# Attention and grouped normalisation over eight images: the hardware loop written out straight, on-chip copies of x and y given up, all of x loaded at the beginning

## The chip, the cores and the metric

The kernel runs on one core of a Trainium2 chip. The metric is the device time of one execution in microseconds (us); lower is better. Before the change the median of three runs is 214.68 us (214.36 to 214.85).

## What is computed

The input x holds 8 images of 128 channels by 1024 pixels (32 x 32), float32. For each image, self-attention over the pixels, with a residual:

```python
x_f = einsum('oc,bcn->bon', Wf, xf) + bf        # 16 channels
x_g = einsum('oc,bcn->bon', Wg, xf) + bg
x_h = einsum('oc,bcn->bon', Wh, xf) + bh        # 128 channels
s = einsum('bci,bcj->bij', x_f, x_g)            # 1024 x 1024 per image
beta = softmax(s, axis=-1)
y = x + gamma[0] * einsum('bci,bij->bcj', x_h, beta)
```

Then a normalisation whose groups are chosen by the data. The cosine similarity of each two channels is averaged over the images, each channel takes the channels least similar to it (4 with itself), and mean and variance come from the sums over those 4 channels:

```python
cos = einsum('bcn,bdn->cd', y_n, y_n) / B       # y_n: rows divided by their norms
_, idx = top_k(-abs(cos).T, 4)
out = gamma * (y - mean) * rsqrt(var + 1e-5) + beta
```

## The kernel before

Channels lie on the 128 partitions. The work is a software pipeline whose stage is one image b; inside a stage the loop runs over 8 tiles t of 128 score rows. On TensorE a stage interleaves, in an order written out by hand: the scores of the tile three ahead (`score`, L617), the attention product of tile t into the PSUM tensor `o_ps` (`attend`, L636; tiles 3 and 7 are split into high and low parts), the projections of the next image (`project_fg`, L606, at t = 1 and 2; `project_values`, L611, at t = 5 and 6), the transposes of the previous image's result (L645), and at the end of the stage its Gram matrix (`gram`, L651). ScalarE does the exponentials (L318), VectorE the row maxima (L404) and the residual y = x + gamma * o (`residual`, L447), GpSimd a part of the operands of the scores. Engines synchronise by semaphores alone.

There is a single `o_ps`. The first attention product of image b + 1 writes its two halves (512 columns each) only after the residual of image b has read them: `attend(..., after=b)` waits on `y_ready` ahead of each half. On TensorE the Gram matrix and one score tile lie between the last attention product of a stage and the first of the next.

The stages 0, 1, 6 and 7 are written out in every engine's program. Stages 2 to 5 are a hardware loop of two iterations with two stages in each (L215). In the loop the image's number is a register, and what is addressed with it goes through `bass.ds(b, 1)`: the image of x in `project_fg` and `residual`, the columns of `sums`, `stats` and `rnorm`.

SyncE's queue issues the transfers. In a stage it waits until the value projection of image b is done, copies image b + 1 by DMA from `x_all` to a fixed buffer `x_cur` (L233), loads image b + 2 from memory (L226), and once the residual of image b - 1 is finished copies it from the fixed buffer `y_cur` into `y_all` (L240). The value projection reads `x_cur`; the residual writes `y_cur`, and the square sums (L348) and transposes read it. The residual's waits in the kernel before:

```python
dve.wait_ge(probs_used, T * (b + 1))
if not first:
    dve.wait_ge(y_kept, 16 * b)
    dve.wait_ge(sq_ready, b)
    dve.wait_ge(yT_made, b)
```

After stage 7 come the last image's Gram matrix, the choice of the groups, the moments, the scaling of `y_all` in place, and the stores, 4.19 MB in all.

Of the kernel before, what the change touches and what calls it, by code (L numbers as in the profile page):

```python
# [52 lines left out]
def build(nc, x, wide, out):  # L53
# [7 lines left out]
    with ExitStack() as ctx:  # L61
# [10 lines left out]
        y_all = sb("y_all", [P, B, N])  # L72
        x_cur = sb("x_cur", [P, N])
        wd = sb("wd", [P, WIDE])
# [16 lines left out]
        squares = sb("squares", [P, N])  # L91
        y_cur = sb("y_cur", [P, N])
        yT = sb("yT", [P, T, 2 * P], F32R)
# [31 lines left out]
        head_in = [sem("head_in0"), sem("head_in1")]  # L125
        x_in = [sem("x_in0"), sem("x_in1")]
        table_in = sem("table_in")
        wfg_in = sem("wfg_in")
        const_in = sem("const_in")
        cur_in = sem("cur_in")  # L130
        warm_set = sem("warm_set")
# [22 lines left out]
        y_ready = sem("y_ready")  # L154
        y_kept = sem("y_kept")
        sq_ready = sem("sq_ready")
# [38 lines left out]

        def image(stack, b):
            return stack[:, bass.ds(b, 1), :].rearrange("p a n -> p (a n)")

        WHOLE = [t for t in range(T) if t not in SPLIT]
# [22 lines left out]

        @block.sync
        def _(sp):
            def load(b, par):
                sp.dma_start(x_all[:, b, :], x[b]).then_inc(x_in[par], 16)  # L226

            def stage(b, par, first=False, previous=True, turn=True, project=True, load_ahead=True, x_count=16):
# [24 lines left out]
            sp.wait_ge(stored, 16 * (B + 1))  # L253
# [43 lines left out]
        def _(act):  # L297
# [39 lines left out]

            def stage(b, par, first=False, previous=True, turn=True, project=True, load_ahead=True, x_count=16):
                for t in range(T):
# [6 lines left out]
                    if t == 0 and previous:  # L346
                        act.wait_ge(y_ready, H * b)
                        nc.scalar.activation(squares[:, :], y_cur[:, :], ACT.Square,  # L348
                                             accum_out=stats[:, bass.ds(b - 1 + B, 1)]).then_inc(sq_ready, 1)
                    if t == 1 and project:  # L350
# [21 lines left out]
            run_stages(act, stage)  # L372

# [13 lines left out]
            square(1)  # L387
            act.wait_ge(y_kept, 16 * L)

            act.wait_ge(shift_ready, 1)  # L390
# [10 lines left out]
        def _(dve):  # L401
# [36 lines left out]

            def residual(b, first):
# [15 lines left out]
            def scale_gram(b, product):  # L455


                dve.wait_ge(gram_made, b + 1)
                dve.wait_ge(rnorm_ready, b + 1)
                nc.vector.tensor_scalar(gram_high[:, :], product[:, 0:P], rnorm[:, bass.ds(b, 1)], 0.5,  # L460
                                        ALU.mult, ALU.mult).then_inc(gram_half, 1)
                dve.wait_ge(gram_half, b + 1)
                nc.vector.scalar_tensor_tensor(gram_rows[:, :], product[:, P:2 * P], rnorm[:, bass.ds(b, 1)],
                                               gram_high[:, :], ALU.mult, ALU.add).then_inc(gram_scaled, 1)

            def add_gram(b, turned):
                dve.wait_ge(gram_turned, b + 1)
                dve.wait_ge(gram_added, b + 1)
                nc.vector.scalar_tensor_tensor(half_cos[:, :], turned, rnorm[:, bass.ds(b, 1)], half_cos[:, :],
                                               ALU.mult, ALU.add).then_inc(gram_added, 1)  # L470

            def stage(b, par, first=False, previous=True, turn=True, project=True, load_ahead=True, x_count=16):
                for t in range(T):
# [12 lines left out]
                    if t == T - 1 and project:  # L486
                        residual(b, first=first)
                    if (project or t + SCALED < T) and (t + SCALED) % T in SPLIT:
# [28 lines left out]
            nc.vector.tensor_copy(ident_b[:, :], ident).then_inc(ident_ready, 1)  # L517
            run_stages(dve, stage)

# [54 lines left out]
            step(nc.vector.tensor_scalar(msc[:, :], mean[:, :], wd[:, GNG:GNG + 1], -1.0, ALU.mult, ALU.mult))  # L574
            dve.wait_ge(y_kept, 16 * L)
            for n, g in enumerate(GROUPS):
# [23 lines left out]
        def _(pe):  # L600
# [4 lines left out]
            def project_fg(b, h):  # L605
                return nc.tensor.matmul(w_ps[:, halves[h]], wd[:, WFG:WFG + P], image(x_all, b)[:, halves[h]],  # L606
                                        start=True, stop=True)
# [50 lines left out]

            def stage(b, par, first=False, previous=True, turn=True, project=True, load_ahead=True, x_count=16):
                for t in range(T):  # L660
# [12 lines left out]
                    if t == 4 and previous:  # L673
                        if project:
                            pe.wait_ge(fg_copied, H * (b + 2))
                        transposes(y_cur, w_ps, range(TH, T)).then_inc(yT_made, 1)
                    if first and t == 0:
# [4 lines left out]
                    if t == 1 and project and not first:  # L682
                        if turn:
                            pe.wait_ge(gram_scaled, b - 1)
                        pe.wait_ge(x_in[1 - par], x_count)
                        project_fg(b + 1, 0).then_inc(fg_proj, 1)
# [8 lines left out]
                    if t == 3 and previous:  # L695
                        if project:
                            pe.wait_ge(fg_copied, H * (b + 1) + 1)
                        else:
                            pe.wait_ge(gram_added, b)
                        transposes(y_cur, w_ps, range(TH))  # L700
# [36 lines left out]
            score(2, 0)  # L737
            run_stages(pe, stage)

# [56 lines left out]
```

## Time and profile before

| | |
|---|---|
| median of 3 runs | 214.68 us (214.36 to 214.85) |
| profiled execution, span from first to last instruction | 211.9 us |
| median of the runs less that span | 2.8 us |
| TensorE busy | 186.4 us, 88% of the span |
| VectorE busy | 173.7 us, 82% |
| ScalarE busy | 143.9 us, 68% |
| GpSimd busy | 34.3 us, 16% |

The profile gives no other time of the profiled execution than its span, so the runs' time outside the span is known only as the difference in the third line. A share of busy time is an average over stages that have different limits. In rows of the profile PE is TensorE, PEld its weight loads, DVE is VectorE, ACT is ScalarE, POOL is GpSimd and SP is SyncE; a q behind the name is that engine's sequencer, which handles instructions ahead of the engine. `L447` is line 447 of the kernel, `out<-in` are the tensors.

### The profile page before, as it was taken

How to read it: one execution, taken by the hardware profiler on the slowest of the kernel's cores; microseconds unless marked ns; L12 is line 12 of the kernel's file. 1: busy time of each engine (PE TensorE's matmuls, PEld its weight loads, DVE VectorE, ACT ScalarE, POOL GpSimd, SP SyncE). 2: the span in 40 equal slices, each digit the busy share in tenths (PEclk: the TensorE clock that was granted, in tenths of full speed). 3: DMA queues.
4: the chain of work that ended last, by engine and by line, in shares of the span. 5: the costliest groups of instructions: out<-in, count | busy, mean ns of one | idle time of the engine just before them, and what ended most of it. 6: DMA issues, size and time to landing. Idle time of an engine off the chain costs nothing.

```text
span 211.9 us, 2596 instructions
## 1 busy us (share of the span) xinstructions
PE 186.4 (88%) x727; PEld 115.2 (54%) x727; DVE 173.7 (82%) x317; ACT 143.9 (68%) x256; POOL 34.3 (16%) x39
## 2 busy tenths in 40 slices
PE   7669979999999999999999999999999999983100
PEld 3435546465765676466756675657465756462000
DVE  6588989979898889979797979887988898766660
ACT  2548976799379955995499658984799378740320
POOL 0200210034003400160007100520034001001400
PEclk9999999999999999999999999999999999997555
DMA  6240002500060007000520052002200020000198
GB/s 207 89 162 0 0 0 100 203 0 0 39 257 3 0 0 292 6 0 3 205 94 0 0 186 111 0 0 99 99 0 0 3 99 0 0 0 0 53 403 336
DMA packets 4904, 16.16 MB, mean 76 GB/s; under 512 B 544, under 2 KB 672, under 8 KB 4896
## 3 DMA queue, kind: packets, MB, share of 16 engines
q1 hardware_dynamic: 4320, 14.68, 18.4%
q10 hardware_dynamic: 576, 1.38, 1.7%
q8 instruction: 4, 0.07, 0.1%
q14 instruction: 4, 0.03, 0.0%
HBM read 4.52 MB, written 4.19 MB: 41 GB/s over the span
## 4 chain that ended last, share of the span: by engine, by line
PE 71%; DVE 13%; ACT 6%; issue 5%; POOL 1%; DVEq 0%; ACTq 0%; POOLq 0%
PE o_ps L636 40%; PE s_ps L617 11%; PE w_ps L611 6%; PE w_ps L606 6%; DVE nmax L404 3%; PE w_ps L651 3%; ACT probs L318 3%; PE w_ps L645 2%; PE o_ps L603 2%; DVE y_all L596 1%; DVE probs_low L418 1%; DVE g_parts L427 1%; DVE y_cur L447 1%; ACT probs_high L324 1%; DVE values L435 1%
## 5 line engine op out<-in xcount | busy, mean ns | idle before, releaser
L318 ACT ACTIVATE probs<-s_ps,nmax 128x1024 f32<-128x1024 f32 x64 | 70.9, 1108 | 40.5 <-DVE nmax L404 40.5
L636 PE MATMUL o_ps<-probs,vnorm 128*128 128x512 f32 x192 | 90.2, 594 | 0.5 <-DVE y_cur L447 0.5
L404 DVE TENSOR_REDUCE nmax<-s_ps 128x1 f32<-128x1024 f32 x64 | 77.9, 1218 | 10.2 <-PE s_ps L617 9.8
L617 PE MATMUL s_ps<-g_parts,f_parts 128*128 128x512 f32 x128 | 51.6, 485 | 4.6 <-ACT probs L318 2.3
L636 PEld LDWEIGHTS o_ps<-probs,vnorm 128*128 128x128 f32 x192 | 35.3, 189 | 28.8 <-issue 23.2
L266 POOL TENSOR_TENSOR f_parts<-fg,fg_neg 64x512 fp32r<-64x512 f32 x14 | 24.0, 1713 | 122.1 <-ACT fg_neg L311 122.1
L617 PEld LDWEIGHTS s_ps<-g_parts,f_parts 128*128 128x128 f32 x128 | 21.2, 190 | 20.7 <-issue 14.0
L418 DVE TENSOR_TENSOR probs_low<-probs,probs_high 128x1024 fp32r<-128x1024 f32 x16 | 19.5, 1221 | 1.3 <-ACT probs_high L324 1.2
L427 DVE TENSOR_TENSOR g_parts<-fg,fg_neg 64x512 fp32r<-64x512 f32 x16 | 13.9, 871 | 6.6 <-ACT fg_neg L311 6.5
L335 ACT ACTIVATE vnorm<-values,rinv 128x128 f32<-128x128 f32 x48 | 18.8, 391 | 0.0
L611 PEld LDWEIGHTS w_ps<-wd,x_cur 128*128 128x128 f32 x112 | 14.7, 192 | 6.7 <-issue 6.7
L324 ACT ACTIVATE probs_high<-probs 128x1024 fp32r<-128x1024 f32 x16 | 16.8, 1048 | 0.0
L606 PE MATMUL w_ps<-x_all,wd 128*128 128x512 f32 (+1 forms) x32 | 16.7, 615 | 0.0
L611 PE MATMUL w_ps<-wd,x_cur 128*128 128x128 f32 x112 | 14.8, 275 | 0.0
L308 ACT ACTIVATE fg<-w_ps,wd 128x512 f32<-128x512 f32 x16 | 10.8, 676 | 3.2 <-PE w_ps L606 3.2
L636 PE MATMUL o_ps<-probs_high,v_high 128*128 128x512 f32 x32 | 12.7, 398 | 0.1
L636 PE MATMUL o_ps<-probs_high,v_low 128*128 128x512 f32 x32 | 12.6, 394 | 0.0
L636 PE MATMUL o_ps<-probs_low,v_high 128*128 128x512 f32 x32 | 12.5, 391 | 0.0
L318 ACT ACTIVATION_READ_ACCUMULATOR probs<-s_ps,nmax 128x1 f32 x64 | 12.4, 194 | 0.0
L311 ACT ACTIVATE fg_neg<-fg,wd 128x512 fp32r<-128x512 f32 x16 | 11.6, 722 | 0.5
L447 DVE SCALAR_TENSOR_TENSOR y_cur<-o_ps,wd,x_all 128x512 f32<-128x512 f32 x14 | 10.0, 749 | 2.0 <-PE o_ps L636 1.7
L452 DVE TENSOR_TENSOR yT<-w_ps,yT 128x512 fp32r<-128x512 f32 x14 | 9.5, 682 | 2.1 <-ACT yT L362 2.1
(90 smaller groups left out, 165.7 us busy)
## 6 DMA issues: line engine op xcount, KB each, us to landing
x_all<-x_dram SPq DMA_DIRECT2D x7, 512.0 KB, 4.0
x_cur<-x_all SPq DMA_DIRECT2D x7, 512.0 KB, 3.2
y_all<-y_cur SPq DMA_DIRECT2D x7, 512.0 KB, 2.9
out_dram<-y_all SPq DMA_DIRECT2D x5, 512.0 KB, 5.8
out_dram<-y_all ACTq DMA_DIRECT2D x2, 512.0 KB, 4.1
x_all<-x_dram SPq DMA_DIRECT2D x2, 256.0 KB, 3.7
out_dram<-y_all SPq DMA_DIRECT2D x2, 256.0 KB, 2.2
wd<-wide_dram ACTq DMA_DIRECT2D x1, 256.0 KB, 4.3
```

The costliest lines, as they stand in the source:

```text
L266: nc.gpsimd.tensor_tensor(f_parts[b % 2][0:KP, halves[h]], fg32[0:KP, halves[h]], fg_neg[0:KP, halves[h]].bitcast(F32), ALU.add).then_inc( ...
L318: nc.scalar.activation(probs[t][:, :], s_ps[t % 2][:, :], ACT.Exp, bias=nmax[:, t:t + 1], accum_out=rsum[:, t:t + 1]).then_inc(exp_done, 1)
L324: nc.scalar.activation(probs_high[SPLIT.index(t)][:, :], probs[t][:, :], ACT.Copy).then_inc(high_ready, 1)
L335: nc.scalar.activation(vnorm[t][:, :], values[par][:, t, :], ACT.Copy, scale=rinv[:, t:t + 1]).then_inc(vn_ready, 1)
L404: nc.vector.reduce_max(nmax[:, t:t + 1], s_ps[t % 2][:, :], AX_X, negate=True).then_inc(max_ready, 1)
L418: nc.vector.tensor_tensor(probs_low[n][:, :], probs[t][:, :], probs_high[n][:, :].bitcast(F32), ALU.subtract).then_inc(low_ready, 1)
L427: nc.vector.tensor_tensor(to[0:KP, columns], fg32[rows, columns], fg_neg[rows, columns].bitcast(F32), ALU.add).then_inc(done, 1)
L447: nc.vector.scalar_tensor_tensor(y_cur[:, halves[h]], o_ps[:, halves[h]], wd[:, GAMMA:GAMMA + 1], image(x_all, b)[:, halves[h]], ALU.mult, ...
L606: return nc.tensor.matmul(w_ps[:, halves[h]], wd[:, WFG:WFG + P], image(x_all, b)[:, halves[h]], start=True, stop=True)
L611: last = nc.tensor.matmul(to[:, t * P:(t + 1) * P], source[:, t * P:(t + 1) * P], wd[:, WHT:WHT + P], start=True, stop=True)
L617: last = nc.tensor.matmul(s_ps[t % 2][:, h], f_parts[par][:, t * P:(t + 1) * P], g_parts[par][:, h], start=True, stop=True)
L636: last = nc.tensor.matmul(o_ps[:, halves[h]], weights[:, :], rows[:, halves[h]], start=(t == 0 and n == 0), stop=(t == T - 1 and n == len( ...
```

## The change

The loop is replaced by eight stages written out, on every engine. The image's number is then a constant everywhere, so `bass.ds` and `image` go. `x_cur` and `y_cur` and their DMA copies go: the value projection reads `x_all[:, b + 1]`, the residual writes `y_all[:, b]`, squares and transposes read it there. The residual loses its three waits for the fixed buffer. SyncE loads all eight images at the beginning; images 2 to 7 wait for the second load of the constants. Each image has its own semaphore.

```diff
-        def run_stages(engine, stage):
-            stage(0, 0, first=True, previous=False, turn=False)
-            stage(1, 1, turn=False)
-            with engine.Fori(0, B // 2 - 2) as i:
-                stage(2 * i + 2, 0, x_count=16 * i + 32)
-                stage(2 * i + 3, 1, x_count=16 * i + 32)
-            stage(B - 2, 0, load_ahead=False, x_count=8 * B)
-            stage(B - 1, 1, project=False)
+        def run_stages(stage):
+            for b in range(B):
+                stage(b, b % 2, first=b == 0, previous=b > 0, turn=b > 1, project=b < L)
...
-            def stage(b, par, ...):                      # SyncE
-                if project:
-                    sp.wait_ge(v_proj, H * (b + 1))
-                    sp.wait_ge(x_in[1 - par], x_count)
-                    sp.dma_start(x_cur[:, :], x_all[:, b + 1, :]).then_inc(cur_in, 16)
-                    if load_ahead:
-                        load(b + 2, par)
-                if previous:
-                    sp.wait_ge(y_ready, H * b)
-                    sp.dma_start(y_all[:, b - 1, :], y_cur[:, :]).then_inc(y_kept, 16)
             for h in range(H):
                 sp.dma_start(x_all[:, 0, halves[h]], x[0][:, halves[h]]).then_inc(head_in[h], 16)
-            load(1, 1)
-            run_stages(sp, stage)
+            for b in range(1, B):
+                if b == 2:
+                    sp.wait_ge(const_in, 16)
+                sp.dma_start(x_all[:, b, :], x[b]).then_inc(x_in[b], 16)
...
-                if not first:
-                    dve.wait_ge(y_kept, 16 * b)
-                    dve.wait_ge(sq_ready, b)
-                    dve.wait_ge(yT_made, b)
                 for h in range(H):
-                    nc.vector.scalar_tensor_tensor(y_cur[:, halves[h]], o_ps[:, halves[h]], wd[:, GAMMA:GAMMA + 1],
-                                                   image(x_all, b)[:, halves[h]], ALU.mult, ALU.add,
-                                                   accum_out=sums[:, h, bass.ds(b, 1)]).then_inc(y_ready, 1)
+                    nc.vector.scalar_tensor_tensor(y_all[:, b, halves[h]], o_ps[:, halves[h]], wd[:, GAMMA:GAMMA + 1],
+                                                   x_all[:, b, halves[h]], ALU.mult, ALU.add,
+                                                   accum_out=sums[:, h, b:b + 1]).then_inc(y_ready, 1)
...
-                        pe.wait_ge(cur_in, 16 * (b + 1))
-                        project_values(x_cur, w_ps, t - 5)
+                        project_values(x_all[:, b + 1, :], w_ps, t - 5)
```

The waits for `y_kept` ahead of the final scaling, on ScalarE and VectorE, go as well.

## Rows read from the trace of the kernel before

**Rows 1.** Busy time by stretch: window, length, busy us (instructions), granted clock, DMA share, GB/s.

```profile
59.20:81.40 22.20, 22.20 (x91) 14.14 (x90) 19.24 (x34) 17.34 (x32) 4.33 (x4) 1.00 0.20 73
...
170.00:188.00 18.00, 17.94 (x68) 10.65 (x67) 14.97 (x30) 12.30 (x23) 1.00 (x2) 1.00 0.07 29
```

**Rows 2.** The chain in the start: a row maximum, and the last scores before TensorE fills.

```profile
12.40 1.14 DVE nmax L404
...
28.18 0.70 PE s_ps L617 x2
```

**Rows 3.** The chain that ended last, at the stages' boundaries: start us, us, what.

```profile
58.27 0.95 PE w_ps L651 x8
59.22 0.46 PE s_ps L617 x2
59.68 1.72 PE o_ps L636 x4
...
81.90 1.83 PE o_ps L636 x4
...
104.23 1.75 PE o_ps L636 x4
...
126.46 1.83 PE o_ps L636 x4
...
148.79 1.81 PE o_ps L636 x4
```

**Rows 4.** Timeline around the residual of image 1: start us, us, instruction.

```profile
57.88 0.39 PE L636 MATMUL o_ps<-probs_low,v_high 128*128 128x512 f32 x1
...
58.31 0.75 DVE L447 SCALAR_TENSOR_TENSOR y_cur<-o_ps,wd,x_all 128x512 f32<-128x512 f32 x1
```

**Rows 5.** Timeline around the residual of image 2, the first in the loop.

```profile
80.10 0.39 PE L636 MATMUL o_ps<-probs_low,v_high 128*128 128x512 f32 x1
...
80.87 0.75 DVE L447 SCALAR_TENSOR_TENSOR y_cur<-o_ps,wd,x_all 128x512 f32<-128x512 f32 x1 [0.43 <-PE o_ps L636]
...
81.55 0.09 DVE L447 DVE_READ_ACCUMULATOR y_cur<-o_ps,wd,x_all  x1
```

**Rows 6.** The instructions of line 447 (residual): count, duration ns min/median/max, first and last start.

```profile
L447 DVE SCALAR_TENSOR_TENSOR y_cur<-o_ps,wd,x_all x14: 744/750/751, 36.5 to 170.4; 128x512 f32<-128x512 f32 x14
...
L447 DVEq FUSED_REGOPS  x8: 87/94/117, 80.7 to 147.8; - x8
```

**Rows 7.** Timeline of TensorE's weight loads at the same boundary.

```profile
81.75 0.30 PEld L636 LDWEIGHTS o_ps<-probs,vnorm 128*128 128x128 f32 x2 [0.28 <-issue]
```

**Rows 8.** The loop's own instructions (line 215) on TensorE, ScalarE and VectorE.

```profile
L215 PEldq COMPARE_BRANCH  x2: 76/158/241, 100.8 to 145.4; - x2
...
L215 ACTq COMPARE_BRANCH  x2: 40/50/59, 102.9 to 147.4; - x2
...
L215 DVEq COMPARE_BRANCH  x2: 50/56/63, 103.9 to 148.2; - x2
```

**Rows 9.** The page's DMA issues: KB each, median us from issue to landing.

```profile
x_all<-x_dram SPq DMA_DIRECT2D x7, 512.0 KB, 4.0
x_cur<-x_all SPq DMA_DIRECT2D x7, 512.0 KB, 3.2
y_all<-y_cur SPq DMA_DIRECT2D x7, 512.0 KB, 2.9
```

**Rows 10.** Timeline of the start: a copy on SyncE's queue, and TensorE's projection of image 1.

```profile
8.94 0.56 SPq L233 DMA_DIRECT2D x_cur<-x_all  x1
...
12.18 1.88 PE L606 MATMUL w_ps<-x_all,wd 128*128 128x512 f32 x4
```

**Rows 11.** The row maxima of line 404: count, duration ns min/median/max.

```profile
L404 DVE TENSOR_REDUCE nmax<-s_ps x64: 1202/1218/1226, 12.3 to 180.1; 128x1 f32<-128x1024 f32 x64
```

**Rows 12.** DMA queues from 29 to 33 us: packets, MB, share of 16 engines.

```profile
q8 instruction: 1, 0.02, 2.0%
```

**Rows 13.** The first line of the profile's page.

```profile
span 211.9 us, 2596 instructions
```

More of the change, by code:

```diff
@@ L72, in build @@
         y_all = sb("y_all", [P, B, N])
-        x_cur = sb("x_cur", [P, N])
         wd = sb("wd", [P, WIDE])
@@ L91, in build @@
         squares = sb("squares", [P, N])
-        y_cur = sb("y_cur", [P, N])
         yT = sb("yT", [P, T, 2 * P], F32R)
@@ L125, in build @@
         head_in = [sem("head_in0"), sem("head_in1")]
-        x_in = [sem("x_in0"), sem("x_in1")]
+        x_in = [None] + [sem(f"x_in{b}") for b in range(1, B)]
         table_in = sem("table_in")
@@ L129, in build @@
         const_in = sem("const_in")
-        cur_in = sem("cur_in")
         warm_set = sem("warm_set")
@@ L154, in build @@
         y_ready = sem("y_ready")
-        y_kept = sem("y_kept")
         sq_ready = sem("sq_ready")
@@ L194, in shifts_for @@
             return next(n for n, g in enumerate(GROUPS) if b < g.stop) + 1
-        def image(stack, b):
-            return stack[:, bass.ds(b, 1), :].rearrange("p a n -> p (a n)")
         WHOLE = [t for t in range(T) if t not in SPLIT]
@@ L224, in _ @@
         def _(sp):
-            def load(b, par):
-                sp.dma_start(x_all[:, b, :], x[b]).then_inc(x_in[par], 16)
-            def stage(b, par, first=False, previous=True, turn=True, project=True, load_ahead=True, x_count=16):
-                if project:
-                    sp.wait_ge(v_proj, H * (b + 1))
-                    sp.wait_ge(x_in[1 - par], x_count)
-                    sp.dma_start(x_cur[:, :], x_all[:, b + 1, :]).then_inc(cur_in, 16)
-                    if load_ahead:
-                        load(b + 2, par)
-                if previous:
-                    sp.wait_ge(y_ready, H * b)
-                    sp.dma_start(y_all[:, b - 1, :], y_cur[:, :]).then_inc(y_kept, 16)
             for h in range(H):
                 sp.dma_start(x_all[:, 0, halves[h]], x[0][:, halves[h]]).then_inc(head_in[h], 16)
-            load(1, 1)
-            run_stages(sp, stage)
+            for b in range(1, B):
+                if b == 2:
+                    sp.wait_ge(const_in, 16)
+                sp.dma_start(x_all[:, b, :], x[b]).then_inc(x_in[b], 16)
             sp.wait_ge(v_out, 1)
@@ L336, in scale_values, with stage @@
                                      scale=rinv[:, t:t + 1]).then_inc(vn_ready, 1)
-            def stage(b, par, first=False, previous=True, turn=True, project=True, load_ahead=True, x_count=16):
+            def stage(b, par, first, previous, turn, project):
                 for t in range(T):
@@ L347, in stage @@
                         act.wait_ge(y_ready, H * b)
-                        nc.scalar.activation(squares[:, :], y_cur[:, :], ACT.Square,
-                                             accum_out=stats[:, bass.ds(b - 1 + B, 1)]).then_inc(sq_ready, 1)
+                        nc.scalar.activation(squares[:, :], y_all[:, b - 1, :], ACT.Square,
+                                             accum_out=stats[:, b - 1 + B:b + B]).then_inc(sq_ready, 1)
                     if t == 1 and project:
@@ L371, in _ @@
                     scale_values(0, t - 1, 0, fresh=True)
-            run_stages(act, stage)
+            run_stages(stage)
             def square(h):
@@ L387, in _ @@
             square(1)
-            act.wait_ge(y_kept, 16 * L)
             act.wait_ge(shift_ready, 1)
@@ L437, in add_value_bias, with residual @@
                                         bias, ALU.add).then_inc(v_ready, 1)
-            def residual(b, first):
+            def residual(b):
                 dve.wait_ge(probs_used, T * (b + 1))
-                if not first:
-                    dve.wait_ge(y_kept, 16 * b)
-                    dve.wait_ge(sq_ready, b)
-                    dve.wait_ge(yT_made, b)
                 for h in range(H):
-                    nc.vector.scalar_tensor_tensor(y_cur[:, halves[h]], o_ps[:, halves[h]], wd[:, GAMMA:GAMMA + 1],
-                                                   image(x_all, b)[:, halves[h]], ALU.mult, ALU.add,
-                                                   accum_out=sums[:, h, bass.ds(b, 1)]).then_inc(y_ready, 1)
+                    nc.vector.scalar_tensor_tensor(y_all[:, b, halves[h]], o_ps[:, halves[h]], wd[:, GAMMA:GAMMA + 1],
+                                                   x_all[:, b, halves[h]], ALU.mult, ALU.add,
+                                                   accum_out=sums[:, h, b:b + 1]).then_inc(y_ready, 1)
             def low_part(tiles, source):
@@ L459, in scale_gram @@
                 dve.wait_ge(rnorm_ready, b + 1)
-                nc.vector.tensor_scalar(gram_high[:, :], product[:, 0:P], rnorm[:, bass.ds(b, 1)], 0.5,
+                nc.vector.tensor_scalar(gram_high[:, :], product[:, 0:P], rnorm[:, b:b + 1], 0.5,
                                         ALU.mult, ALU.mult).then_inc(gram_half, 1)
                 dve.wait_ge(gram_half, b + 1)
-                nc.vector.scalar_tensor_tensor(gram_rows[:, :], product[:, P:2 * P], rnorm[:, bass.ds(b, 1)],
+                nc.vector.scalar_tensor_tensor(gram_rows[:, :], product[:, P:2 * P], rnorm[:, b:b + 1],
                                                gram_high[:, :], ALU.mult, ALU.add).then_inc(gram_scaled, 1)
@@ L468, in add_gram, with stage @@
                 dve.wait_ge(gram_added, b + 1)
-                nc.vector.scalar_tensor_tensor(half_cos[:, :], turned, rnorm[:, bass.ds(b, 1)], half_cos[:, :],
+                nc.vector.scalar_tensor_tensor(half_cos[:, :], turned, rnorm[:, b:b + 1], half_cos[:, :],
                                                ALU.mult, ALU.add).then_inc(gram_added, 1)
-            def stage(b, par, first=False, previous=True, turn=True, project=True, load_ahead=True, x_count=16):
+            def stage(b, par, first, previous, turn, project):
                 for t in range(T):
@@ L486, in stage @@
                     if t == T - 1 and project:
-                        residual(b, first=first)
+                        residual(b)
                     if (project or t + SCALED < T) and (t + SCALED) % T in SPLIT:
@@ L517, in _ @@
             nc.vector.tensor_copy(ident_b[:, :], ident).then_inc(ident_ready, 1)
-            run_stages(dve, stage)
+            run_stages(stage)
             for h in range(H):
@@ L605, in project_fg @@
             def project_fg(b, h):
-                return nc.tensor.matmul(w_ps[:, halves[h]], wd[:, WFG:WFG + P], image(x_all, b)[:, halves[h]],
+                return nc.tensor.matmul(w_ps[:, halves[h]], wd[:, WFG:WFG + P], x_all[:, b, halves[h]],
                                         start=True, stop=True)
@@ L657, in turn_gram, with stage @@
                 nc.tensor.transpose(to, gram_rows[:, :], ident).then_inc(gram_turned, 1)
-            def stage(b, par, first=False, previous=True, turn=True, project=True, load_ahead=True, x_count=16):
+            def stage(b, par, first, previous, turn, project):
                 for t in range(T):
@@ L675, in stage @@
                             pe.wait_ge(fg_copied, H * (b + 2))
-                        transposes(y_cur, w_ps, range(TH, T)).then_inc(yT_made, 1)
+                        transposes(y_all[:, b - 1, :], w_ps, range(TH, T)).then_inc(yT_made, 1)
                     if first and t == 0:
@@ L684, in stage @@
                             pe.wait_ge(gram_scaled, b - 1)
-                        pe.wait_ge(x_in[1 - par], x_count)
+                        pe.wait_ge(x_in[b + 1], 16)
                         project_fg(b + 1, 0).then_inc(fg_proj, 1)
@@ L699, in stage @@
                             pe.wait_ge(gram_added, b)
-                        transposes(y_cur, w_ps, range(TH))
+                        transposes(y_all[:, b - 1, :], w_ps, range(TH))
                     if t in (5, 6) and project:
-                        pe.wait_ge(cur_in, 16 * (b + 1))
                         if previous:
@@ L737, in _ @@
             score(2, 0)
-            run_stages(pe, stage)
+            run_stages(stage)
             for h in range(H):
```

1 line of the change is left out of this document (removed).

## The prediction

> **What bounds the kernel now.** I read the views in this order: busy time by stretch, the chain that ended last, then the instructions and timelines around the stages' boundaries, because the change alters who does what there. The first thing to see is that TensorE has no idle time in the middle of the kernel: in the stretch of stage 2 it is busy 22.20 of 22.20 us, at a granted clock of 1.00, while VectorE is busy 19.24 us, ScalarE 17.34 us and the DMA engines a fifth of the time [rows 1]. So from about 28 us, where TensorE fills [rows 2], to about 170 us, only what delays TensorE counts. Before 28 us the chain alternates between VectorE, ScalarE and TensorE [rows 2]; after 170 us the last stage runs without a projection [rows 1].
>
> The chain must then be read at the boundaries of the stages, the one place where TensorE needs something from VectorE at once: a free `o_ps`. From the last attention product of a stage it has a Gram matrix of 0.95 us and a score tile of 0.46 us to do, and then the first product of the next stage, 1.72 us when nothing is late [rows 3]. At the boundary after image 1 it is 1.72. After images 2, 3, 4 and 5 it is 1.83, 1.75, 1.83 and 1.81. These four are the residuals in the hardware loop.
>
> **Why these four are longer.** The residual of image 1 starts at 58.31, when the last attention product ends at 57.88 + 0.39 = 58.27: 0.04 us later [rows 4]. That of image 2 starts at 80.87 after an end at 80.10 + 0.39 = 80.49: 0.38 us later [rows 5]. The difference, 0.34 us, is in the instructions that VectorE's sequencer handles: 8 register operations at line 447, from 80.7 to 147.8 us, of 94 ns in the median, two for each of the four residuals in the loop [rows 6]. They make the addresses of image b. Two of them are 0.19 us; the rest of the 0.34 I put down to their dispatch, without a row for it. The first half's sum is read out by 81.55 + 0.09 = 81.64, and TensorE's weight load for the next product comes at 81.75 [rows 5, 7]. So the residual's lateness reaches TensorE, but only by what the 1.41 us of cover leaves.
>
> **The change part by part.**
>
> Register operations removed. The four residuals start up to 0.34 us earlier. TensorE gets back only its excess: (1.83 - 1.72) + (1.75 - 1.72) + (1.83 - 1.72) + (1.81 - 1.72) = 0.34 us in all [rows 3]; each excess is under 0.34, so each goes whole, and behind it TensorE's own work is the bound again. The bounds: 0 if another signal of the handover is late instead, and 4 x 0.34 = 1.36 us if the whole lateness counted. I take 0.34, since the boundary after image 1 has the written-out form already and shows 1.72.
>
> The loop's own instructions removed. Its compare-and-branch takes 50 ns in the median on ScalarE, 56 on VectorE and at most 241 ns on TensorE's sequencer [rows 8]. On TensorE it falls at 100.8 and 145.4 us, nearly 3 us ahead of the boundary products at 104.23 and 148.79 [rows 3, 8], in time that the queued matmuls cover. Value: 0; without that cover at most 2 x 0.24 = 0.5 us.
>
> Copies of x removed. The one for image 1 is issued at 8.94 us and lands about 3.2 us later [rows 9, 10]; the projection that reads it comes behind the scores at 28.18 [rows 2]. In a stage the copy is issued after one value projection and is wanted by the next, most of a stage later. Nothing waits for it: 0. The value projection reads other addresses of the same shape.
>
> Copies of y and the residual's three waits removed. A copy lands 2.9 us after its issue [rows 9], and the next residual comes a stage, 22.2 us, later [rows 1], so the slack is over 19 us. The residual of image 1 has all three waits in its program and still starts 0.04 us after its last product [rows 4]: they cost 0. The waits ahead of the final scaling fall tens of us after the last copy: 0.
>
> Loads moved to the start. Images 0 and 1 stay first on SyncE's queue, and images 2 to 7 wait for the last constants, so nothing needed early is pushed back; TensorE projects image 1 at 12.18 [rows 10]. Nothing else is queued on SyncE until the first store. Six loads of 512 KB at 4.0 us each are at most 24 us end to end [rows 9], so all of x is there by about 31 us, and image 2 is wanted one stage after image 1. What they could cost is contention with the start's chain. The row maximum takes 1202 to 1226 ns over all 64, with and without transfers beside it [rows 11], so 2% is the most that the rows admit: over the chain from 7 to 28 us [rows 2] that is 0.4 us. I take 0, and keep 0.4 for the range.
>
> Program grown by two stages' instructions. Instruction code arrives by DMA as well: one packet in the window from 29 to 33 us, 2.0% of 16 engines x 4 us = 1.3 us [rows 12], and TensorE shows no gap then. The loads are over or nearly so. I take 0.
>
> The branch back in the loop takes no longer than 0.24 us on any of the three engines, and after it VectorE's and ScalarE's branches at 50 to 60 ns show no fetch [rows 8]. The Trainium skill (Runtime: NRT & Kernel Launch, section Instruction fetch mechanics) says that a taken branch whose target is outside the window of two pages must fetch the target by DMA before it goes on. By that rule writing the loop out would give back a stall; the trace here does not agree, with its 50 to 241 ns.
>
> **Sum.** Against the profiled execution: 211.9 - 0.34 = 211.6 us of span [rows 13]. The median of the runs is 2.8 us above the profiled span; I leave that part unchanged, and predict 214.68 - 0.34 = 214.3 us, or 0.16% less.
>
> **The rivals.**
>
> *No change.* If something else at the handover ends as late as the residual does, for instance the exchange of semaphores, the products keep 1.8 us: 214.7. Against it stands the boundary after image 1 [rows 3].
>
> *Faster by more.* If earlier residuals also let VectorE's following row maxima, and by them the exponentials, run earlier where TensorE waits for these, up to the whole lateness counts: 214.68 - 1.36 = 213.3. Against it: TensorE is busy 22.20 of 22.20 us [rows 1]. In the same case belongs a stall at the branch: one fetch of 1.3 us by [rows 12], at the one back edge, gives 214.68 - 0.34 - 1.3 = 213.0. The branch's own row speaks against it [rows 8]. The branch's part of this case gets 0.05. It is the time that the rule quoted above from the Trainium skill (Runtime: NRT & Kernel Launch, section Instruction fetch mechanics) would give.
>
> *Slower.* The loads of images 2 to 7 slow the start's chain, where an engine's delay goes straight to the end. Place: from about 7 us, while the loads run, before TensorE fills at 28 us. With the 0.34 regained, it takes over 0.34 + 0.43 = 0.8 us to be slower by 0.2%: 4% of a chain of 21 us, twice the spread of [rows 11]. A slowing of 5% gives 214.3 + 1.05 = 215.4; at the 2% of the rows it is 214.7 and no more than the same. For it: never before have loads run through this chain for so long. Against it: the rows of equal length.
>
> **How the numbers follow.** The forecast gets 0.62, no change 0.08, faster by more 0.18 (0.05 of it the branch), slower by contention 0.12. A measurement of this kernel can tell about 0.2%, 0.43 us, from no change, so that "faster" begins at 214.25, just under my forecast: I put a third of the forecast's 0.62 there (0.20), since its terms are known to some 0.1 us and the runs differ by 0.5. Faster is 0.20 + 0.18 = 0.38; same is 0.42 + 0.08 = 0.50; slower 0.12. The range reaches down to 213.6, which takes in most of the 1.36, and up to 215.0, which holds the 0.4 of contention on top of no gain (215.1) nearly whole; outside it lie the branch's case and heavy contention, some 0.15.
>
> **What would show each step.** Right: no register operations at the residual; its start within 0.05 us of the last attention product after images 2 to 5; the first product of stages 3 to 6 at 1.72 us; every stage from 2 to 5 at 22.2 us; row maxima and exponentials before 28 us as long as now, and TensorE full at 28.2 us. Wrong: TensorE filling earlier or later than 28.2 us would mean that the loads or the shorter waits touch the start; a gap in TensorE between 36 and 170 us would be instruction code coming late; a first product that keeps 1.8 us would mean that the register operations were not its cause; and a span shorter by 0.34 beside an unchanged time would put a cost outside the span.

## The result and the profile after

| | before | after |
|---|---|---|
| median of 4 runs | 214.52 us (214.27 to 214.85) | 213.58 us (213.54 to 213.71) |
| span of the profiled execution | 211.9 us | 211.8 us |

The ratio is 0.9954, 95% interval 0.9940 to 0.9968: 0.46% faster. The prediction had 214.3 us and a range that began at 213.6, so the time lies just under the range, and the gain is 0.94 us against the 0.34 that were forecast. The two profiled spans show hardly any of it. Where the rest of the gain lies is the question of this study.

In the middle of the kernel, from 28 to 170 us, the steps came out as forecast. Busy time by stretch (window, length, busy us of TensorE, weight loads, VectorE, ScalarE, GpSimd, granted clock, DMA share, GB/s), after:

```profile
59.20:81.40 22.20, 22.20 (x91) 14.14 (x90) 19.63 (x36) 17.36 (x33) 4.34 (x4) 1.00 0.00 1
170.00:188.00 18.00, 17.91 (x68) 10.65 (x67) 14.79 (x31) 12.18 (x24) 1.00 (x2) 1.00 0.00 0
```

TensorE is the bound as in [rows 1]; only the DMA share went from 0.20 to 0. The chain that ended last, at the start of stages 2 to 6, and ahead of them the scores behind which TensorE is full:

```profile
28.17 0.69 PE s_ps L583 x2
...
59.66 1.72 PE o_ps L602 x4
...
81.88 1.72 PE o_ps L602 x4
...
104.10 1.72 PE o_ps L602 x4
...
126.32 1.72 PE o_ps L602 x4
...
148.54 1.72 PE o_ps L602 x4
```

Against [rows 3], the 1.83, 1.75, 1.83 and 1.81 us are all 1.72, and the first product of stage 6 starts at 148.54 instead of 148.79. The residual's line no longer has a register operation:

```profile
L414 DVE SCALAR_TENSOR_TENSOR y_all<-o_ps,wd,x_all x14: 747/750/753, 36.4 to 170.1; 128x512 f32<-128x512 f32 x14
```

The row maxima are as long as in [rows 11], so the loads beside them do not slow them:

```profile
L376 DVE TENSOR_REDUCE nmax<-s_ps x64: 1204/1224/1225, 11.6 to 179.7; 128x1 f32<-128x1024 f32 x64
```

TensorE fills at 28.17 us, before at 28.18 [rows 2]. That the two agree is luck. The granted clock from 10 to 20 us, first before and then after (the columns are those above):

```profile
10.00:20.00 10.00, 7.65 (x22) 3.87 (x23) 8.56 (x12) 5.76 (x12) 0.53 (x1) 1.00 0.29 105
```

```profile
10.00:20.00 10.00, 9.13 (x23) 4.60 (x23) 7.92 (x13) 5.79 (x12) 0.00 (x0) 0.83 0.48 196
```

In the execution before, the clock stayed at 2.4 GHz; in the one after it stood at the 1.2 GHz level (0.50) from 12 to 14 us. Against that, the execution after began earlier. The first scores wait for the second half of their operand g, which VectorE starts to make at 8.67 us after, and before at:

```profile
9.36 1.73 DVE L427 TENSOR_TENSOR g_parts<-fg,fg_neg 64x512 fp32r<-64x512 f32 x1
```

From the start of this instruction to the full TensorE are 18.82 us before and 19.50 us after: the lower clock cost some 0.65 us, and the beginning 0.69 us earlier hid it. The early loads are not the cause, for with staged loads both cases occur as well: 18.83 us at the full clock (the third experiment below, and VectorE's loop alone), 19.47 us with the drop (TensorE's loop alone, and the padded loop). At the same clock the early loads cost at most 0.03 us. This varying start is one reason why the spans of one kernel differ, by up to 0.9 us in the kernel before, and why medians are compared below.

So the span ought to be 0.34 us shorter, and in the profile it is so at 170 us: the last residual that the chain shows starts at 169.39 instead of 169.74. Some 0.2 us are lost again behind 190 us, where TensorE's granted clock from 192 to 196 us was 0.54 in this execution and 0.71 in the one before: two transposes take 0.41 and 0.49 us there, 0.34 each before.

Each run comes with its own span, so that the time can be split. The table shows medians; "outside" is the median of time less span.

| kernel | runs | time | span | outside |
|---|---|---|---|---|
| before (beside the first group of experiments) | 17 | 214.56 | 212.2 | 2.50 |
| after | 4 | 213.58 | 211.8 | 1.82 |

The gain is 0.4 us inside the span and 0.7 us outside it (in medians; the times themselves differ by 0.94 to 0.98).

### The profile page after: what moved, and what is told of

It reads as the page before. It is cut to its first block, busy times and chain, and to the rows that moved or that the text cites. A ratio compares the mean times of both kernels' runs of the same rounds, so it can differ in the third digit from the quotient of the medians.

```text
span 211.8 us, 2308 instructions
## 1 busy us (share of the span) xinstructions
PE 187.0 (88%) x727; PEld 115.9 (55%) x727; DVE 174.3 (82%) x317; ACT 144.4 (68%) x256; POOL 34.4 (16%) x39
## 4 chain that ended last, share of the span: by engine, by line
PE 73%; DVE 11%; ACT 6%; issue 5%; POOL 1%; DVEq 0%; ACTq 0%; POOLq 0%
PE o_ps L602 40%; PE s_ps L583 12%; PE w_ps L572 7%; PE w_ps L577 6%; PE w_ps L617 3%; PE w_ps L611 2%; DVE nmax L376 2%; ACT probs L292 2%; PE o_ps L569 2%; DVE y_all L562 1%; DVE probs_low L390 1%; DVE g_parts L399 1%; DVE y_all L414 1%; ACT probs_high L298 1%; ACT fg_neg L285 1%
## 5 line engine op out<-in xcount | busy, mean ns | idle before, releaser
L577 PEld LDWEIGHTS w_ps<-wd,x_all 128*128 128x128 f32 x112 | 14.7, 192 | 6.7 <-issue 6.7
L572 PE MATMUL w_ps<-x_all,wd 128*128 128x512 f32 x32 | 17.6, 647 | 0.0
L577 PE MATMUL w_ps<-wd,x_all 128*128 128x128 f32 x112 | 14.8, 275 | 0.0
L572 PEld LDWEIGHTS w_ps<-x_all,wd 128*128 128x128 f32 x32 | 6.6, 208 | 7.9 <-issue 6.8
L380 DVE RECIPROCAL rinv<-rsum 128x1 f32<-128x1 f32 x64 | 10.0, 156 | 1.1 <-ACT probs L292 0.4
```

The costliest lines, as they stand in the source:

```text
L577: last = nc.tensor.matmul(to[:, t * P:(t + 1) * P], source[:, t * P:(t + 1) * P], wd[:, WHT:WHT + P], start=True, stop=True)
```

## The experiments

**The parts of the change.** Four kernels separate loop, copies and loads. The first is the kernel before with the loop alone written out:

```diff
-            stage(0, 0, first=True, previous=False, turn=False)
-            stage(1, 1, turn=False)
-            with engine.Fori(0, B // 2 - 2) as i:
...
+            for b in range(B):
+                stage(b, b % 2, first=b == 0, previous=b > 0, turn=b > 1, project=b < L,
+                      load_ahead=b < B - 2, x_count=16 * (b // 2 + 1))
```

> The loop is written out, and nothing else is changed: both copies and the staged loads stay. Every theory expects the residuals after images 2 to 5 to start within 0.05 us of the last attention product and the span up to 170 us to be 0.34 us shorter. They differ in the rest of the 0.94 us that the whole change gained, some 0.6 us, which the two profiles do not show inside the span. Loop theory (the hardware loop costs time outside the span): the whole gain comes here, ratio 0.995 to 0.996, time less span about 1.8 us. Transfer theory (each transfer issued adds to what lies around the span): only the 0.34 us, ratio 0.998 to 0.999, time less span as in the kernel before.

Measured: 213.64 us, ratio 0.9958 (0.9945 to 0.9971), span 211.8, outside 1.83. The whole gain comes with the loop alone.

The second adds the early loads to it and keeps both copies:

```diff
             for b in range(1, B):
...
                 sp.dma_start(x_all[:, b, :], x[b]).then_inc(x_in[b], 16)
+            for b in range(B):
+                if b < L:
+                    sp.wait_ge(v_proj, H * (b + 1))
+                    sp.wait_ge(x_in[b + 1], 16)
+                    sp.dma_start(x_cur[:, :], x_all[:, b + 1, :]).then_inc(cur_in, 16)
+                if b > 0:
+                    sp.wait_ge(y_ready, H * b)
+                    sp.dma_start(y_all[:, b - 1, :], y_cur[:, :]).then_inc(y_kept, 16)
```

> The loop written out and all of x loaded at the beginning, but the copies through x_cur and y_cur kept, with their waits: the whole change without its middle part. Loop theory: as fast as the whole change, ratio 0.995 to 0.996. Transfer theory: 14 transfers more than the whole change, so the time less the span stays as before, ratio 0.998 to 0.999.

Measured: 213.66 us, ratio 0.9950 (0.9932 to 0.9968), span 211.85, outside 1.79. Fourteen transfers more cost nothing. (One of the six runs took 212.82 us with a span of 211.0; it has no trace.)

The third is the changed kernel with staged loads:

```diff
-                if b == 2:
-                    sp.wait_ge(const_in, 16)
+                if b >= 2:
+                    sp.wait_ge(v_proj, H * (b - 1))
```

> The whole change, but image b is loaded only when the value projection of image b - 2 is done, so the loads are spread over the kernel as before. Loop theory and transfer theory: as the whole change, ratio 0.995 to 0.996. A third theory, that the early loads matter (contention in the start, or transfers late in the kernel), expects a difference from the whole change of at least 0.2 us; inside the start, before 28 us, the projections of image 1 would differ from the whole change's.

Measured: 213.74 us, ratio 0.9961 (0.9946 to 0.9975), span 211.9, outside 1.83. As the whole change within the runs' spread.

The fourth keeps the loop and the copies and moves the loads:

```diff
+            if waits:                                    # TensorE and SyncE
+                for b in range(3, B):
+                    engine.wait_ge(x_in[b], 16)
             with engine.Fori(0, B // 2 - 2) as i:
-                stage(2 * i + 2, 0, x_count=16 * i + 32)
-                stage(2 * i + 3, 1, x_count=16 * i + 32)
+                stage(2 * i + 2, 0)
+                stage(2 * i + 3, 1)
```

> The hardware loop and the copies stay, only the loads go to the beginning (the waits of TensorE and SyncE for images 3 to 7 stand ahead of the loop). Loop theory and transfer theory: no change, ratio 0.999 to 1.001, the first products after images 2 to 5 still 1.8 us. The theory of the early loads expects a part of the 0.6 us here: ratio 0.997 to 0.998.

Measured: 214.73 us, ratio 1.0002 (0.9991 to 1.0014), span 212.2, outside 2.47. The early loads alone do nothing for the median; one of the 13 runs, the one with a trace, took 212.47 us, and the last experiments come back to it. The transfer theory and the theory of the early loads are out.

**Which engine's loop.** In the next four kernels everything is as in the first experiment (copies and staged loads), and one engine's program alone keeps the hardware loop:

```diff
-        def run_stages(engine, stage):
+        def run_stages(engine, stage, looped=False):     # looped=True for one engine
+            if looped:
+                ...                                      # the stages with Fori, as before
+                return
+            for b in range(B):
```

> Everything written out but VectorE's program, which keeps the hardware loop; copies and staged loads as before. The theory of the residual's register operations: the first products after images 2 to 5 take 1.83, 1.75, 1.83, 1.81 us again and the span grows by 0.34 us against the written-out kernel (212.2 against 211.8), with no other engine's loop needed. Rival: the register operations of TensorE or SyncE in the loop are what delayed these products; then they stay at 1.72. For the time outside the span (2.5 us with all four loops, 1.8 with none): if every engine's loop has a share, about 2.0; if VectorE's loop alone has it, 2.5; if VectorE's has none, 1.8.

Measured: 214.66 us, ratio 0.9997 (0.9986 to 1.0009), span 212.2, outside 2.44. VectorE's loop alone gives back both parts. The chain shows the first products late again:

```profile
82.10 1.83 PE o_ps L641 x4
...
104.44 1.81 PE o_ps L641 x4
...
126.74 1.82 PE o_ps L641 x4
...
149.06 1.81 PE o_ps L641 x4
```

> Only TensorE's program keeps the hardware loop. First products after images 2 to 5 at 1.72 us and the span as without loops, 211.8, since TensorE's sequencer runs nearly 3 us ahead. Time outside the span: 2.5 if TensorE's loop alone has the 0.65 us, about 2.0 if each engine has a share, 1.8 if it has none.

Measured: 213.61 us, ratio 0.9946 (0.9926 to 0.9966), span 211.8, outside 1.81.

> Only ScalarE's program keeps the hardware loop. Span as without loops, 211.8. Time outside the span: 2.5 if ScalarE's loop alone has the 0.65 us, about 2.0 if each engine has a share, 1.8 if it has none.

Measured: 213.57 us, ratio 0.9940 (0.9920 to 0.9961), span 211.75, outside 1.80.

> Only SyncE's program keeps the hardware loop, with the addresses of its transfers in registers. Span as without loops, 211.8. Time outside the span: 2.5 if SyncE's loop alone has the 0.65 us, about 2.0 if each engine has a share, 1.8 if it has none. Before any loop the trace has two more register moves on SyncE in the preamble, which makes SyncE the likeliest single one.

Measured: 213.91 us, ratio 0.9956 (0.9942 to 0.9969), span 212.1, outside 1.81. Nothing outside; the span is 0.3 us longer. In the profiled execution all of it lies in the start: VectorE's second half of g begins at 9.11 us instead of 8.67, and TensorE fills at 28.58 instead of 28.17. The beginning varies as much among kernels without a loop (8.51 and 9.15 us in two padded ones below), so nothing ties the 0.3 us to SyncE's loop. My guess that SyncE was the likeliest fell. The first products after images 2 to 5 are at 1.72 us in all three.

**Loop or place.** The trace also records the transfers that bring instruction code, those behind the last instruction too. In the kernel before and in the two others whose outside part is 2.4 to 2.5 us (early loads alone, VectorE's loop alone), a block of 8 KB is fetched 2.3 us behind the last instruction; in the kernels of this study so far whose outside part is 1.8 us it is fetched 17 to 19 us before the end. The queue of code from 212 to 216 us in the kernel before (span 211.9), and from 190 to 195 us in the changed kernel:

```profile
q14 instruction: 2, 0.02, 1.5%
```

```profile
q14 instruction: 1, 0.01, 0.6%
```

This queue carries the code of several engines, and the trace does not name them. That the block in question is VectorE's is read from which program moves it, here and in the experiments that follow. The kernel before has a second block 1.3 us behind its last instruction, and ScalarE's loop alone has one at 1.5 us, with 1.80 us outside. So the loop may matter only because it makes VectorE's program shorter and moves its end against the boundaries of these blocks. To tell this apart, VectorE's program is made longer by harmless instructions, with and without the loop:

```diff
                 for t in range(T):
+                    if t == T - 1 and project:
+                        for k in range(9):               # 2, 4, 9, 12 or 13
+                            nc.vector.memset(pad[:, k:k + 1], 0.0)
```

> The kernel before, loop and all, with 9 tiny memsets of a scratch column on VectorE in each written stage, ahead of its last row maximum, where it idles 0.88 us: VectorE's program is 45 instructions longer. Two theories for the 0.65 us outside the span, which belong to VectorE's program. Loop theory: the loop itself costs it; then time less span stays 2.5. Place theory: in the kernels with VectorE's loop, VectorE's program ends just at a boundary of the blocks in which instruction code is fetched, and a block of 8 KB is fetched after the last instruction, while in the written-out kernels that fetch comes some 20 us before the end; then 45 instructions more move the fetch into the kernel, and time less span falls to 1.8 with the loop kept. The span stays 212.2, or grows by some 0.1 if the memsets are not hidden.

Measured: 213.93 us, ratio 0.9969 (0.9954 to 0.9983), span 212.15, outside 1.78. The loop is there, and the cost outside the span is gone: the loop theory fell. The block is now fetched at 192.5 us. From 212 to 216 us (span 211.6) one is left:

```profile
q14 instruction: 1, 0.01, 0.9%
```

It comes 1.3 us behind the last instruction, as in the kernel before, and costs nothing. So a fetch behind the end is not a cost as such: what went with the 0.65 us is the one at 2.3 us.

> The changed kernel with 9 tiny memsets in each of seven stages, 63 instructions more on VectorE. Loop theory: time less span stays 1.8. Place theory: the block boundary, now about 35 instructions ahead of the end, is passed, and the next one lies some 30 instructions behind the end; the fetch comes after the last instruction, and time less span is between 1.8 and 2.5, depending on how many instructions stand behind the kernel's own. Span 211.8 to 212.0.

Measured: 213.81 us, ratio 0.9965 (0.9952 to 0.9978), span 212.0, outside 1.82.

> As the run before with 13 memsets a stage, 91 instructions more, so that VectorE's written-out program ends at the same place before a block boundary as the one with the loop. Loop theory: time less span stays 1.8. Place theory: 2.5, with no loop in any program. Span 211.8 to 212.2 (13 memsets may reach beyond the idle 0.88 us).

Measured: 213.68 us, ratio 0.9962 (0.9947 to 0.9977), span 211.8, outside 1.85. The place theory in this form failed: at the place where I had put the boundary, no block is fetched at the end, and nothing is lost.

Two more kernels with the loop have 2 and 4 memsets in each written stage.

> The kernel before, loop kept, with 2 tiny memsets in each written stage: VectorE's program is 10 instructions longer. With 45 the time less the span had fallen from 2.4 to 1.8 us. If the block boundary lies only a few instructions behind the end of VectorE's program, 10 are enough to move the fetch into the kernel: 1.8. If it lies further behind, or if it is the amount of work that matters and not the place, 2.4 stays. Span 212.2 either way.

Measured: 214.61 us, ratio 1.0000 (0.9989 to 1.0011), but span 212.8 and outside 1.79. The loss has moved into the span, where the profile can show it.

> The same with 4 memsets in each written stage, 20 instructions more. Place theory: 1.8 us outside the span, since 20 is more than the 3 to 10 instructions at which the counts of the traces put the boundary behind the end. Against it: 2.4. Span 212.2.

Measured: 214.10 us, ratio 0.9976 (0.9964 to 0.9988), span 212.3, outside 1.81. With ten instructions more it is gone from both.

The DMA view of the kernel with 10 instructions more, from 204 to 214 us: GB/s in 40 slices, then the queue of code:

```profile
GB/s 393 377 360 426 361 459 393 410 410 393 410 360 410 393 426 393 377 393 459 410 443 360 426 377 410 410 426 410 410 442 66 16 33 0 0 0 0 0 0 0
...
q14 instruction: 1, 0.01, 0.2%
```

The same stretch of the kernel with 20 more, 204 to 213 us:

```profile
GB/s 382 400 382 346 455 401 455 382 455 364 382 437 364 400 419 419 437 328 455 400 382 473 328 419 437 400 419 364 419 437 400 419 346 437 18 0 0 0 0 0
```

With 10, a block of code comes at 205.5 us, in the middle of the final stores, and the stores end with three slices at 66, 16 and 33 GB/s, 0.75 us in which hardly anything moves: a remainder that lies late. With 20, VectorE's block comes at 201.0 us, when the stores have hardly begun, and they end at full rate. Issue to landing of the five stores of whole images, min/median/max, with 10 and then with 20:

```profile
DMA to landing us min/median/max: 2.7/6.5/6.9
```

```profile
DMA to landing us min/median/max: 2.8/5.7/6.2
```

Before, it is 2.6/5.8/6.2. So the slowest store takes 0.7 us more when the block is fetched among the stores. This is as much as lay outside the span when it was fetched behind them; that the two have one cause is likely and not shown.

> The changed kernel with 12 memsets in each of seven stages, 84 instructions more, so that the next block boundary is some 9 instructions behind the end of VectorE's program, as in the kernel with the loop; with 63 and 91 nothing had changed. If any late boundary costs, 2.4 us outside the span. If it takes the loop as well (its branch back disturbs which blocks are already there), 1.8.

Measured: 213.61 us, ratio 0.9948 (0.9930 to 0.9966), span 211.8, outside 1.81. Again no block of VectorE's is fetched near the end.

**A way on.** The traces of the start pointed to something else.

> Another matter: the changed kernel, but GpSimd's first operand product (its line 246) waits until VectorE has made both halves of g. In the usual trace GpSimd starts 0.07 us ahead of VectorE's second half, and this half takes 1.73 us instead of 0.69; in one profile of the kernel with the loop and the loads first, both started together, VectorE's took 0.69, and the whole kernel was 2 us shorter. If it is GpSimd's start ahead of VectorE's that costs, the half takes 0.69 us in each run, and the span falls by 1.0 us (ratio to the changed kernel 0.995), or up to 2 if TensorE's clock holds through the shorter gap. If the two seconds of the start are a matter of the early loads or of chance, no change.

```diff
             pool.wait_ge(zeros_set, 4)
+            pool.wait_ge(g_ready, H)
```

Measured: 212.81 us, ratio 0.9924 (0.9903 to 0.9945), span 210.6, outside 1.95. The start of the changed kernel, and then of this one:

```profile
8.60 1.25 POOL L246 TENSOR_TENSOR f_parts<-fg,fg_neg 64x512 fp32r<-64x512 f32 x1 [7.77 <-ACT fg_neg L285]
8.67 1.73 DVE L399 TENSOR_TENSOR g_parts<-fg,fg_neg 64x512 fp32r<-64x512 f32 x1
```

```profile
8.80 0.69 DVE L400 TENSOR_TENSOR g_parts<-fg,fg_neg 64x512 fp32r<-64x512 f32 x1
...
9.66 1.29 POOL L247 TENSOR_TENSOR f_parts<-fg,fg_neg 64x512 fp32r<-64x512 f32 x1 [8.84 <-DVE g_parts L400]
```

Out of each other's way the two take 0.69 and 1.29 us; when GpSimd's begins 0.07 us ahead, VectorE's takes 1.73. TensorE's idle time ahead of the first scores falls from 2.25 to 1.23 us, by 1.0 us. TensorE fills at 26.58 us instead of 28.17: most of the rest of this is the clock, which did not drop in this execution. The Trainium skill (SBUF — State Buffer, section Who interferes with whom) says that a VectorE instruction with two SBUF inputs contends with a GpSimd instruction that reads SBUF; the rows agree.

> The changed kernel with GpSimd waiting for VectorE's half of g in three places: once at the start (as in the run that gave 212.81 us) and for both halves of image 1, where VectorE's halves still take 1.59 and 1.70 us beside GpSimd's and the scores of image 1 wait for the second. Expected: both halves at 0.69 us, the scores of image 1 0.7 to 0.8 us earlier (25.8 instead of 26.6), and a median of about 212.1, ratio to the kernel before 0.988. If ScalarE's exponentials are what these scores wait for, no gain on 212.81.

```diff
                     pool.wait_ge(neg_ready, H * b + h + 1)
+                    if b == 1:
+                        pool.wait_ge(g_ready, H * b + h + 1)
```

The wait at the start stays in. Measured: 211.92 us, ratio 0.9872 (0.9852 to 0.9892), span 209.95, outside 1.98. VectorE's halves are alike over the whole kernel now:

```profile
L402 DVE TENSOR_TENSOR g_parts<-fg,fg_neg x16: 685/686/689, 7.3 to 156.0; 64x512 fp32r<-64x512 f32 x16
```

TensorE is full at 25.65 us instead of 28.17:

```profile
25.65 0.73 PE s_ps L586 x2
```

This version beats the kernel before by 1.28% and the changed one by 0.8%.

## Why the prediction was wrong

**Register operations removed: right, in mechanism, place and size.** 0.34 us was forecast at four named products; all four are at 1.72 us, stage 6 is 0.25 us and the last stage 0.35 us earlier. That they belong to VectorE and to nothing else is shown by the kernel with VectorE's loop alone, in which they return (1.83, 1.81, 1.82, 1.81), and by those with a loop on TensorE, ScalarE or SyncE, in which they do not. What makes up the 0.15 us of the residual's delay beyond the two register operations was not tried.

**Copies, waits, early loads, the loop's own branches: 0 each, as forecast.** The experiments with copies (213.66), with staged loads (213.74) and with early loads alone (214.73 beside 214.56) show it for the first three; for the branches, the kernels with a loop on TensorE or ScalarE (213.61 and 213.57). Two readings on the way to these zeros do not hold. "TensorE full at 28.2 us" was named as a sign of being right and was met, but by two differences that cancel, as shown above; what shows that the loads cost nothing is the start at equal clock. And the prediction reads from the branches' own rows that they "show no fetch": a block of 8 KB is fetched at 105.4 us, 1.4 us behind VectorE's branch back, and at 105.2 us with VectorE's loop alone, while none comes there without that loop or with VectorE's program padded. Whether the branch calls for it or the place in the program is open. Nothing waits for it: VectorE's instructions follow each other without a gap from 103.2 to 108.1 us.

**The step that failed:** "The median of the runs is 2.8 us above the profiled span; I leave that part unchanged". It fell by 0.65 to 0.7 us. Behind it stands a second one: of the "Program grown by two stages' instructions" the prediction says "I take 0". I had looked for code that arrives late during the kernel and found no gap, which was right; I had not asked where the last block falls. The 2.8 was also mis-sized: it set a median of runs against one of the shorter spans. In 17 runs of the kernel before, the spans reach from 211.7 to 212.6 and the outside part is 2.50.

**What took its place.** The cost is tied to VectorE's program: to its loop alone in one comparison, to its length in another. It goes together with the place of one block of code. Fetched 2.3 us behind the last instruction: 0.65 us outside the span (kernel before, and VectorE's loop alone). Among the stores: 0.6 us inside it (10 instructions more). At 201 us or earlier: nothing (20 and 45 more, and every written-out kernel). A hardware loop is not enough for the loss, and it need not go for the gain: padded, it costs nothing outside.

**What stays open.** Why the written-out kernels with 63, 84 and 91 instructions more fetch no block near the end; whether a loop is a condition for the cost is therefore not settled. Against it stands one run: the kernel in which GpSimd waits once has no loop, and one of its four runs took 212.97 us with a span of 210.5, 2.47 us outside, where the other three have 1.90 to 1.95. That run has no trace. That the fetch delays the one DMA engine that carries it, and with it that engine's part of the stores, is argued from the three slow slices, not shown. For the part outside the span the trace has the fetches and no row that says what waits for them.

**The rivals.** "Faster by more" had 0.18 and named 213.3 us, near the time, but by mechanisms that were not at work: TensorE took back only its excess, and the loop's branch cost nothing where it stands. The kernels with a loop on TensorE or ScalarE alone take 213.6 us both, as without a loop. By the rule of the Trainium skill quoted there (Runtime: NRT & Kernel Launch, section Instruction fetch mechanics), a taken branch stalls on a fetch when its target is outside the window of two pages; no such stall shows here, and no row says whether the targets lay outside it. "Slower by contention" is not borne out either: 19.50 against 19.47 us at the same clock, with early and with staged loads.

## What to carry to other kernels

The median of the runs and the span of a profile are two quantities: take both from the same executions, and ask of a change to a program's length what it does behind the last instruction, as 20 instructions that do nothing gained 0.6 us here. A variable address costs something only where an engine is waited for at once: read the handovers, not the busy shares. Two profiles can agree in a number by luck: compare the granted clock and the first instruction before two starts are called equal. And a gain found by accident in one profile (a start 2 us shorter) was worth more than the change itself: compare the first microseconds of several executions.

## What the runs showed of the hardware

With 0, 10 and 20 more instructions on VectorE, loop kept, the outside part is 2.5, 1.8 and 1.8 us and the span 212.2, 212.8 and 212.3, while a block of VectorE's code is fetched at 2.3 us behind the last instruction, among the final stores, and ahead of them. So a shift of 20 instructions moves a 214 us kernel by 0.6 us.

VectorE's sums for g and GpSimd's for f, both 64x512 float32 with two inputs, get in each other's way by their order: VectorE's takes 1.73 us when GpSimd's begins 0.07 us ahead, and 0.69 when both begin at once, with GpSimd's at 1.84 instead of 1.25. Of the traces of kernels without the added waits, one shows the second order: the loop with early loads, 212.47 us where its median is 214.73. It fills TensorE at 26.23 us, 1.94 earlier than the changed kernel's trace: 1.03 by the order, some 0.67 by the clock, which did not drop, and 0.24 by an earlier beginning.
